# Up products of a routed expert layer with the weights as the stationary operand

## The chip, the cores and the metric

One core of one Trainium2 chip. The metric is the device time of one execution in microseconds. A profiled execution also gives a span, from the first to the last instruction; all rows below are of that execution.

## What is computed

Input x is 4096 tokens (8 x 512) of 256 numbers. Three blocks follow each other, and the first and third have the same form and weights:

```
x = x + 0.5 * ffn(layernorm(x))
x = x + attention(layernorm(x))        # top-8 earlier tokens, gelu, per sequence of 512
x = x + 0.5 * ffn(layernorm(x))

ffn: scores over 8 experts -> softmax -> best 2 of 8, their weights made to sum to 1
     expert e:  (silu(h @ w1[e].T) * (h @ w3[e].T)) @ w2[e].T      # 256 -> 512 -> 256
```

## The kernel before

**Tiles of tokens.** A router ranks each token within its two experts, GpSimd scatters the normalised rows to a buffer in HBM (`hs`) ordered by expert, and the layer runs over 71 tiles of 128 rows, 142 for both layers. A tile belongs to one expert, whose number is read from a table into a register ("which", L1116), since it depends on the data. Rows and weights are split into a high and a low fp16 part, and a product is the sum of three (high x high, high x low, low x high).

**One tile, in order.** "load" (L986) is a DMA transpose from HBM that puts the 256 inner numbers on the partitions (`HT`, 3 buffers). "up" (L1117 to L1128) makes two products of 128 tokens x 512, w = 0 (w1) and w = 1 (w3), each in one PSUM bank with the tokens on the partitions: `HT` is the stationary side, 512 columns of the weights move, six matmuls for each product. "tanh" (ScalarE, L1256) is silu of the first into `TH` (2 buffers), "gate" (VectorE, L1650) multiplies by the second, "high" (ScalarE, L1265) and "glow" (VectorE, L1656) split the result into its fp16 parts in `GP` (3 buffers). Tokens are still on the partitions there, and "down" needs the 512 inner numbers on them, so "gt" (SyncE, L1003) is a DMA transpose from `GP` to `GH` (3 buffers). The third buffers of `GP` and `GH` lie in slot 25 of the weights' tensor `W`, so rows of the trace call them t_W. "down" (L1129 to L1140) is twelve matmuls with `GH` stationary and 256 columns of w2 moving; "evict" (ScalarE, L1272) and "store" (SyncE, L1011) bring its 128 x 256 to HBM. Later GpSimd gathers each token's two rows ("fetch", L936) and VectorE adds them ("join", L1665).

**What sets the order.** `make_plan` (L290) is a list scheduler that runs when the program is built. Each kind of step has an engine and a cost (`STAGE`, L103) and a priority offset (`EASE`, `EARLY`, `HEAD`, `TAIL`); the resulting single order is followed by every engine. Eight attention batches of 512 tokens stand between the layers, and their steps are interleaved with tiles of both layers. `PARTS` and `KNOWN` (L24, L26) tell after how many token tiles of routing a partial table of expert tiles is made: 8 and 32 in the first layer, 12, 20 and 32 in the second. A gather of a token tile needs the stores of all expert tiles up to `last_tile` (L266).

The lines of the up and down products that the rows below name:

```
for db in range(2):
    for k, (hl, wl) in enumerate(((0, 0), (0, 1), (1, 0))):
        t = eng.matmul(B[b][:], HT[n % 3][:, (2 * hl + db) * 128:(2 * hl + db) * 128 + 128],
                       W16[:, bass.ds(expert[n] * 4096 + (db * 2048 + wl * 1024 + w * 512), 512)], ...)
for fb in range(4):
    for k, (gl, wl) in enumerate(((0, 0), (0, 1), (1, 0))):
        t = eng.matmul(B[b][:, 0:256], GH[n % 3][:, gl, fb * 128:fb * 128 + 128],
                       W16[:, bass.ds(expert[n] * 2048 + (W2OFF + wl * 1024 + fb * 256), 256)], ...)
```

Of the kernel before, what the change touches and what calls it, by code (L numbers as in the profile page):

```python
# [23 lines left out]
PARTS = (((0, 8), (1, 8), (1, 12), (1, 16), (1, 20), (1, 24), (1, 28), (1, 32)),  # L24
         ((0, 12), (0, 20), (1, 20), (1, 24), (1, 28), (1, 30), (1, 31), (1, 32)))
KNOWN = ((8, 32), (12, 20, 32))  # L26

# [62 lines left out]
class Want:  # L90
# [22 lines left out]
    "scatter": ("POOL", 2.35, 2.5), "count": ("PE", 0.2, 0), "table": ("DVE", 3.6, 0), "ypos": ("DVE", 4.8, 0),  # L113
    "zero": ("POOL", 0.5, 0), "pads": ("SP", 9.0, 2.5), "load": ("SP", 1.25, 2.2), "which": ("PE", 0.05, 0), "up": ("PE", 1.3, 0),
    "tanh": ("ACT", 0.6, 0), "gate": ("DVE", 0.66, 0), "high": ("ACT", 0.53, 0), "glow": ("DVE", 0.61, 0),
    "gt": ("SP", 1.27, 2.4), "down": ("PE", 1.32, 0), "evict": ("ACT", 0.27, 0), "store": ("SP", 0.6, 2.0),
    "fetch": ("POOL", 2.3, 2.8), "join": ("DVE", 0.93, 0), "ht": ("SP", 1.4, 3.2), "qk": ("PE", 1.3, 0),
    "qkout": ("ACT", 0.5, 0), "qklow": ("DVE", 0.65, 0), "sim": ("PE", 0.0, 0), "sco": ("PE", 0.0, 0),
# [8 lines left out]

DMA = {"load": 0.8, "gt": 1.6, "turn": 1.6, "ht": 3.2, "pt": 0.4, "store": 0.35, "fetch": 0.85, "scatter": 0.85, "out": 0.35}

EASE = {
    "fetch": 0.67, "join": 0.06, "stats": 2.9, "aggr": 1, "root": 1.46, "shift": 1.26, "normal": 0.6, "nhi": 0,
    "low": 2.79, "ht": -0.1, "qk": 0.67, "qkout": 3.45, "qklow": 0.63, "sim": 0.54, "sco": 0.28, "top": 2,
    "veil": 0.03, "mask": 1.99, "exp": -0.28, "mix": 1.94, "phi": 0.95, "plo": 0.76, "pt": 4.24, "msg": 0.6,
    "blend": 0.77, "affine": -0.19, "gelu": 0.52, "resid": 4.99, "turn": 1.73, "score": 0.6, "rcopy": 2.01,
    "rtop": 1, "rsel": -0.01, "rexp": -1.5, "rweight": 2.73, "rank": 0.05, "rpos": 2, "scatter": -1.5, "out":
    -0.66, "count": 0.95, "table": 0.2, "zero": 1.29, "pads": -0.11, "ypos": -0.41, "sum": -0.14, "scale":
    -0.38, "small": 0.44, "heads": 2, "wh": -0.47, "wl": 0.21, "gain": -0.49, "mixed": 3, "minus": -0.65,
    "expo": -0.91, "plus": 1.2, "loga": 1.2, "factors": 2.18, "load": -0.11, "which": 0, "up": 0.09, "down":
    -0.01, "tanh": 0.3, "gate": 0.43, "high": 0.44, "glow": 0.41, "gt": 0.3, "evict": -0.14, "store": 0.68}  # L140
EARLY = {
    "stats": 0.6, "aggr": 0.87, "root": -0.4, "shift": 0.43, "normal": -0.89, "nhi": 1, "low": 0.81, "flip":
    -0.12, "flop": -0.16, "score": 0.74, "rcopy": 0.53, "rtop": 0.06, "rsel": 0.3, "rexp": -1.19, "rweight":
    -0.09, "rank": 0.48, "rpos": 0, "scatter": -1.5}
HEAD = {
    "load": 0.34, "which": 0, "up": 0.38, "down": 0.16, "tanh": 0.7, "gate": 0.08, "high": 4.52, "glow": 0.6,
    "gt": 0, "evict": 4.53, "store": -0.61}
TAIL = {
    "fetch": -0, "join": -0.42, "load": 0.5, "which": 0.77, "up": 0, "down": 0, "tanh": 0, "gate": 1.81, "high":
    3.34, "glow": 0.89, "gt": -0.14, "evict": -0.79, "store": 3}  # L150
NORM = ("stats", "aggr", "root", "shift", "normal", "nhi", "low", "turn", "score", "flip", "flop")
HOP = 0.22
LAG = 3
PS = 1

TWO = 80

# [132 lines left out]
def make_plan():  # L290
# [48 lines left out]
    def scalars():  # L339
        yield Want("mixed", (), (("up", (10, 0)),))  # L340
        yield Want("minus", ())
        yield Want("expo", ())
        yield Want("plus", ())
        yield Want("loga", ())
        yield Want("factors", ())
# [163 lines left out]
    def tile(kind, key, after=(), **more):  # L509
        return Want(kind, key, after, chain=False, **more)  # L510

    def loads():
        for n, (L, j) in enumerate(seq):
            k = table_for(L, j)
            use["tab", n] = k
            known = (L, KNOWN[L][k])
            r = router_at(*known)
            after = (("table", (L, k)), ("scatter", r + (7 if L == 0 else 3,)))
            after += (("pads", (L,)),) if KNOWN[L][k] == NT else ()
            yield tile("load", (n,), after + ((("up", (n - 3, 1)),) if n >= 3 else ()))  # L520

    def whiches():
        for n, (L, j) in enumerate(seq):
            yield tile("which", (n,), (("table", (L, table_for(L, j))),) + ((("up", (n - 1, 1)),) if n else ()))
# [6 lines left out]
    def downs():  # L531
        for n in range(N):
            yield tile("down", (n,), (("gt", (n,)), ("wl", (23,))), takes=((("y", n), ys if n < TWO else ys2, n, 1),))

# [9 lines left out]
    def highs():  # L544
        for n in range(N):
            yield tile("high", (n,), (("gate", (n,)), ("wl", (15 if n < 2 else 23,))) + ((("gt", (n - LAG,)),) if n >= LAG else ()))

    def glows():
        for n in range(N):
            yield tile("glow", (n,), (("high", (n,)),))  # L550

    def turned():
        for n in range(N):
            yield tile("gt", (n,), (("glow", (n,)),) + ((("down", (n - LAG,)),) if n >= LAG else ()))

# [5 lines left out]
    def stores():  # L561
        for n in range(N):
            yield tile("store", (n,), (("evict", (n,)),))

    P.run([prepare(), final(), first_routers(), tables(0), tables(1), sums(), scales(), split(), split2(),
           scalars(), loads(), whiches(), ups(), downs(), tanhs(), gates(), highs(), glows(), turned(),
           evicts(), stores()])
# [3 lines left out]
def macaron_kernel(nc, x_d, wk_d, wqk_d, gw_d, gain_d, bias_d, lg_d, out_d, hs_d, ys_d):  # L571
    P, seq = make_plan()
    use, nth = P.use, P.nth
    with ExitStack() as ctx:
# [94 lines left out]
        wqs = [SIM[0][:, 64 * i:64 * i + 64].bitcast(F16).rearrange("p (a b) -> p a b", a=2) for i in range(2)]  # L669
        GP = [sb(f"gp{i}", [128, 2, 512], F16) for i in range(2)]  # L670
        GH = [sb(f"gh{i}", [128, 2, 512], F16) for i in range(2)]
        GP.append(W[:, 25, 0:512].bitcast(F16).rearrange("p (a b) -> p a b", a=2))
        GH.append(W[:, 25, 512:1024].bitcast(F16).rearrange("p (a b) -> p a b", a=2))
        YO = [W[:, 24, D * i:D * i + D] for i in range(3)]
# [12 lines left out]
        d_ph = [sem(f"d_ph{i}") for i in range(2)]  # L687
        d_gt = [sem(f"d_gt{i}") for i in range(3)]
        d_g = [[sem(f"d_g{i}{h}") for h in range(2)] for i in range(6)]
# [266 lines left out]
        def _(eng):  # L956
# [8 lines left out]
            for kind, key in P.order:  # L965
# [22 lines left out]
                elif kind == "pads":  # L988
# [5 lines left out]
                    for i in range(8):  # L994
                        row = eng.value_load(PADI[0:1, i:i + 1], min_val=0, max_val=SPARE - 128)
                        eng.dma_start(hs_d[L][bass.ds(row, 128), :], zrow).then_inc(d_pad, 16)
                elif kind == "gt":
                    n, = key
                    e.wait_ge(s_gl, n + 1)
                    if n >= 3:  # L1000
                        e.wait_ge(s_y, n - 2)
                    e.wait_ge(s_wl, 24)
                    eng.dma_start(GH[n % 3][:, :, :].rearrange("p a (b c) -> p (a b) c", c=128),  # L1003
                                  GP[n % 3][:, :, :].rearrange("p a b -> p (a b)"),
                                  transpose=True).then_inc(d_gt[n % 3], 16)
                elif kind == "store":
# [34 lines left out]
        def _(eng):  # L1041
            e = Eng(eng)
            expert = {}
            for kind, key in P.order:
# [72 lines left out]
                elif kind == "up":  # L1117
# [4 lines left out]
                    e.wait_ge(free[b], turn)  # L1122
                    for db in range(2):
                        for k, (hl, wl) in enumerate(((0, 0), (0, 1), (1, 0))):
                            t = eng.matmul(B[b][:], HT[n % 3][:, (2 * hl + db) * 128:(2 * hl + db) * 128 + 128],  # L1125
                                           W16[:, bass.ds(expert[n] * 4096 + (db * 2048 + wl * 1024 + w * 512), 512)],
                                           start=db == 0 and k == 0, stop=db == 1 and k == 2)
                    t.then_inc(s_x3 if w else s_x1, 1)  # L1128
                elif kind == "down":  # L1129
                    n, = key  # L1130
                    e.wait_ge(d_gt[n % 3], 16 * (n // 3 + 1))
                    e.wait_ge(s_wl, 24)
# [61 lines left out]
        def _(eng):  # L1194
# [4 lines left out]
            for kind, key in P.order:  # L1199
# [57 lines left out]
                elif kind == "high":  # L1257
                    n, = key
                    b, turn, _ = use["x", n, 1]
                    e.wait_ge(free[b], turn + 1)  # L1260
                    if n == 2:
                        e.wait_ge(s_wl, 24)
                    if n >= 3:
                        e.wait_ge(d_gt[n % 3], 16 * (n // 3))
                    eng.activation(GP[n % 3][:, 0, :], TH[n % 2][:], ACT.Copy).then_inc(s_gh, 1)  # L1265
                elif kind == "evict":
# [55 lines left out]
        def _(eng):  # L1322
# [21 lines left out]
            for kind, key in P.order:  # L1344
# [307 lines left out]
                elif kind == "glow":  # L1652
                    n, = key
                    th, gp = TH[n % 2], GP[n % 3]
                    e.wait_ge(s_gh, n + 1)
                    eng.tensor_tensor(gp[:, 1, :], th[:], gp[:, 0, :], ALU.subtract).then_inc(s_gl, 1)  # L1656
                elif kind == "join":
# [120 lines left out]
```

## Time and profile before

| | |
|---|---|
| time, median of 3 runs | 1013.96 us (1002.34 to 1165.29) |
| profiled execution: its own time, span | 1015.91 us, 1014.2 us |
| granted TensorE clock, mean | 0.891 |
| PE (matmuls) busy | 751.1 us, 74% |
| PEld (weight loads) busy | 442.9 us, 44% |
| DVE (VectorE) busy | 580.1 us, 57% |
| ACT (ScalarE) busy | 517.1 us, 51% |
| POOL (GpSimd) busy | 346.8 us, 34% |
| hardware DMA queue of SyncE | 99.22 MB, 48.7% of 16 engines' span |

PE is the matmuls and PEld the loads of the stationary side, which overlap them. A letter q behind an engine is its sequencer: waits, register work and DMA issues, none of which count as busy. A matmul's duration in the rows includes its way through the array, so matmuls in a stream overlap, and their pace is read from starts.

### The profile page before, as it was taken

The page shows a single profiled execution, that of the slowest core. Times are in us where ns is not written, and L with a number is a line of the kernel's source. Part 1 is how long each engine was busy: PE and PEld are TensorE (multiplying, and loading weights), DVE is VectorE, ACT ScalarE, POOL GpSimd, SP SyncE. Part 2 cuts the span into 40 slices and gives each one's busy share as a digit, 9 for nine tenths or more (in the row PEclk, how much of TensorE's full clock was granted, in tenths as well). Part 3 has the DMA queues.
Part 4 walks back from the last instruction along what each step waited for, and adds up shares of the span by engine and source line. Part 5 has one row for each costly group of instructions (what it writes and reads, how often), then busy time and mean ns, then how long its engine had stood idle before and what let it go on. Part 6 is the DMA issues. An engine that isn't in the chain of part 4 may idle for free.

```text
span 1014.2 us, 17647 instructions
## 1 busy us (share of the span) xinstructions
PE 751.1 (74%) x4673; PEld 442.9 (44%) x4673; DVE 580.1 (57%) x1655; ACT 517.1 (51%) x957; POOL 346.8 (34%) x372
## 2 busy tenths in 40 slices
PE   1642654998889876887878797879896898558982
PEld 0531322554445543544545454445553454234542
DVE  5456953532367764776958586777565232134445
ACT  3527832332449863867767585769542333123321
POOL 2454581000341337153543626251411000623443
PEclk9665677999999988898989899899998999879996
DMA  9821145555685467576776777575967656647887
GB/s 357 366 79 52 63 139 131 116 110 115 146 161 101 104 146 157 100 150 142 144 151 123 166 124 160 119 151 112 172 137 166 117 110 120 144 100 167 174 194 193
DMA packets 321833, 146.50 MB, mean 144 GB/s; under 512 B 289616, under 2 KB 310736, under 8 KB 320976
## 3 DMA queue, kind: packets, MB, share of 16 engines
q1 hardware_dynamic: 308592, 99.22, 48.7%
q0 software_dynamic: 12288, 33.57, 11.8%
q10 hardware_dynamic: 864, 12.58, 3.0%
q8 instruction: 48, 0.79, 0.4%
q14 instruction: 41, 0.34, 0.1%
HBM read 33.89 MB, written 41.94 MB: 75 GB/s over the span
## 4 chain that ended last, share of the span: by engine, by line
SPq 23%; PE 22%; DMA 13%; DVE 12%; issue 11%; another core or an unknown queue 10%; ACT 8%; POOL 1%; ACTq 0%; POOLq 0%; DVEq 0%
PE B L1125 11%; SPq L986 7%; PE B L1137 7%; DMA t_gh<-t_gp 5%; SPq L1003 4%; SPq L979 4%; DMA t_hta<-t_s 4%; SPq L1011 3%; SPq L1028 2%; DMA t_W<-t_W 2%; DVE t_th L1650 2%; DVE t_W L1425 2%; PE B L1150 2%; ACT t_hp L1225 1%
## 5 line engine op out<-in xcount | busy, mean ns | idle before, releaser
L1125 PE MATMUL B<-t_W,t_ht 128*128 x1704 | 418.0, 392 | 59.8 <-ACT t_th L1256 26.6
L1125 PEld LDWEIGHTS B<-t_W,t_ht 128*128 128x128 f16 x1704 | 170.3, 100 | 249.4 <-issue 100.1
L1650 DVE SCALAR_TENSOR_TENSOR t_th<-B,t_K,t_th 128x512 f32<-128x512 f32 x142 | 106.1, 748 | 169.3 <-PE B L1125 92.2
L1137 PE MATMUL B<-t_W,t_gh 128*128 x1140 | 149.9, 283 | 35.1 <-DMA t_gh<-t_gp 18.7
L936 POOL DMA_INDIRECT t_hp<-ys,t_POSY x64 | 62.4, 974 | 282.8 <-DMA ys<-t_W 203.7
L915 POOL DMA_INDIRECT hs<-t_s,t_POS x112 | 120.9, 1080 | 98.5 <-DVE t_POS L1553 69.7
L1137 PEld LDWEIGHTS B<-t_W,t_gh 128*128 128x128 f16 x1140 | 112.3, 101 | 76.6 <-issue 49.8
L1256 ACT ACTIVATE t_th<-B,t_K 128x512 f32<-128x512 f32 x142 | 96.8, 684 | 87.3 <-PE B L1125 56.1
L1272 ACT ACTIVATE t_W<-B 128x256 f32<-128x256 f32 x142 | 52.9, 376 | 131.9 <-PE B L1137 84.7
L1265 ACT ACTIVATE t_gp<-t_th 128x512 f16<-128x512 f32 x95 | 59.2, 624 | 82.3 <-DVE t_th L1650 55.7
L1656 DVE TENSOR_TENSOR t_gp<-t_th,t_gp 128x512 f16<-128x512 f32 x95 | 66.9, 704 | 49.2 <-ACT t_gp L1265 47.6
L1137 PE MATMUL B<-t_W 128*128 x564 | 76.2, 288 | 23.3 <-DMA t_W<-t_W 18.9
L1137 PEld LDWEIGHTS B<-t_W 128*128 128x128 f16 x564 | 57.2, 103 | 44.2 <-issue 30.0
L945 POOL TENSOR_TENSOR t_hp<-t_hp,t_W 128x256 f32<-128x256 f32 x32 | 25.8, 807 | 147.4 <-DVE t_hp L1726 147.2
L936 POOL DMA_INDIRECT t_s<-ys,t_POSY x64 | 62.1, 970 | 19.5 <-issue 19.5
L907 POOL TENSOR_TENSOR t_ve<-t_ve,t_mhalf 128x4 f32<-128x4 f32 x24 | 26.2, 1094 | 102.8 <-DVE t_ve L1465 99.9
L1164 PE MATMUL B<-t_hta 128*128 128x128 f16 (+3 forms) x192 | 36.6, 333 | 28.6 <-issue 17.6
L1225 ACT ACTIVATE t_hp<-t_X,t_ve 128x256 f32<-128x256 f32 x96 | 49.6, 589 | 13.0 <-DVE t_ve L1471 12.9
L1656 DVE TENSOR_TENSOR t_W<-t_th,t_W 128x512 f16<-128x512 f32 x47 | 32.5, 691 | 34.5 <-ACT t_W L1265 34.4
L1265 ACT ACTIVATE t_W<-t_th 128x512 f16<-128x512 f32 x47 | 29.3, 623 | 36.1 <-DVE t_th L1650 28.1
L1256 ACT ACT_TABLE_LOAD x33 | 42.3, 1283 | 2.8 <-DVE t_gp L1656 1.2
L1688 DVE MAX8 t_at<-B 128x8 f32<-128x128 f32 (+3 forms) x32 | 15.8, 494 | 41.5 <-remote 36.5
(196 smaller groups left out, 926.7 us busy)
## 6 DMA issues: line engine op xcount, KB each, us to landing
ys<-t_W SPq DMA_DIRECT2D x142, 128.0 KB
t_W<-wk ACTq DMA_DIRECT2D x6, 2048.0 KB, 14.9
t_X<-x SPq DMA_DIRECT2D x8, 512.0 KB, 7.4
out<-t_X SPq DMA_DIRECT2D x7, 512.0 KB
hs<-t_ph SPq DMA_DIRECT2D x18, 128.0 KB
t_ht<-hs SPq DMA_TRANSPOSE x142
hs<-t_s,t_POS POOLq DMA_INDIRECT x112
t_gh<-t_gp SPq DMA_TRANSPOSE x95
```

What stands on the lines that cost most here:

```text
L915: eng.indirect_dma_start(hs_d[L], bass.IndirectOffsetOnAxis(ap=POS[:, k, t:t + 1], axis=0), S16[slot][:, j % 4, :], None).then_inc(d_sc[sl ...
L936: eng.indirect_dma_start(yg[:, k, :], None, ys_d[L][0:128 * last + 128, :], bass.IndirectOffsetOnAxis(ap=POSY[:, k, tile:tile + 1], axis=0 ...
L979: row = eng.value_load(tab[j:j + 1, 1:2], min_val=0, max_val=SPARE)
L986: eng.dma_start(HT[n % 3][:].rearrange("p (a b) -> p a b", a=4), hs_d[L][bass.ds(row, 128), :], transpose=True).then_inc(d_in[n % 3], 16)
L1125: t = eng.matmul(B[b][:], HT[n % 3][:, (2 * hl + db) * 128:(2 * hl + db) * 128 + 128], W16[:, bass.ds(expert[n] * 4096 + (db * 2048 + wl * ...
L1137: t = eng.matmul(B[b][:, 0:256], GH[n % 3][:, gl, fb * 128:fb * 128 + 128], W16[:, bass.ds(expert[n] * 2048 + (W2OFF + wl * 1024 + fb * 25 ...
L1225: eng.activation(hp[:, j, :], X[:, t0 + j, :], ACT.Identity, bias=ve[:, 2, j:j + 1], scale=ve[:, 1, j:j + 1]).then_inc(s_hp, 1)
L1256: eng.activation(TH[n % 2][:], B[b][:], ACT.Silu, scale=K[:, 0:1]).then_inc(free[b], 1)
L1265: eng.activation(GP[n % 3][:, 0, :], TH[n % 2][:], ACT.Copy).then_inc(s_gh, 1)
L1272: eng.activation(YO[n % 3], B[b][:, 0:256], ACT.Copy).then_inc(free[b], 1)
L1650: eng.scalar_tensor_tensor(out=th[:], in0=B[b1][:], scalar=K[:, 7:8], in1=th[:], op0=ALU.mult, op1=ALU.mult).then_inc(free[b1], 1)
L1656: eng.tensor_tensor(gp[:, 1, :], th[:], gp[:, 0, :], ALU.subtract).then_inc(s_gl, 1)
```

## The change

The matmuls of "up" swap their sides: 128 columns of the weights are stationary and the 128 tokens of `HT` move, once for each of four blocks fb of the 512 inner numbers, into 128 columns of the same bank. A product is 24 matmuls. Its result has the inner number (within the block) on the partitions and block and token along the free side. The element-wise steps stay as they are, on 128 x 512. "high" and "glow" write `GH` directly, "gt" and `GP` go, "down" waits for "glow", and "high" waits for "down" three tiles before; two of the three `GH` buffers lie in slot 25 of `W`, so every "high" waits until the weights are split. In the planner the costs of up and ht, the priority offsets and `TWO` are new, and the second layer's partial tables come after 16 and 24 token tiles.

```diff
-         ((0, 12), (0, 20), (1, 20), (1, 24), (1, 28), (1, 30), (1, 31), (1, 32)))
-KNOWN = ((8, 32), (12, 20, 32))
+         ((0, 16), (0, 24), (1, 24), (1, 28), (1, 30), (1, 31), (1, 32)))
+KNOWN = ((8, 32), (16, 24, 32))
...
-    "up": ("PE", 1.3, 0),
+    "up": ("PE", 1.42, 0),
-    "gt": ("SP", 1.27, 2.4),
-    "ht": ("SP", 1.4, 3.2),
+    "ht": ("SP", 3.1, 2.9),
...
-TWO = 80
+TWO = 60
...
-            yield tile("down", (n,), (("gt", (n,)), ("wl", (23,))), takes=(...))
+            yield tile("down", (n,), (("glow", (n,)), ("wl", (23,))), takes=(...))
...
-            yield tile("high", (n,), (("gate", (n,)), ("wl", (15 if n < 2 else 23,))) + ((("gt", (n - LAG,)),) if n >= LAG else ()))
+            yield tile("high", (n,), (("gate", (n,)), ("wl", (23,))) + ((("down", (n - LAG,)),) if n >= LAG else ()))
...
-                elif kind == "gt":
-                    n, = key
-                    e.wait_ge(s_gl, n + 1)
-                    if n >= 3:
-                        e.wait_ge(s_y, n - 2)
-                    e.wait_ge(s_wl, 24)
-                    eng.dma_start(GH[n % 3][:, :, :].rearrange("p a (b c) -> p (a b) c", c=128),
-                                  GP[n % 3][:, :, :].rearrange("p a b -> p (a b)"),
-                                  transpose=True).then_inc(d_gt[n % 3], 16)
...
-                    for db in range(2):
-                        for k, (hl, wl) in enumerate(((0, 0), (0, 1), (1, 0))):
-                            t = eng.matmul(B[b][:], HT[n % 3][:, (2 * hl + db) * 128:(2 * hl + db) * 128 + 128],
-                                           W16[:, bass.ds(expert[n] * 4096 + (db * 2048 + wl * 1024 + w * 512), 512)],
-                                           start=db == 0 and k == 0, stop=db == 1 and k == 2)
+                    for fb in range(4):
+                        for db in range(2):
+                            for k, (hl, wl) in enumerate(((0, 0), (1, 0), (0, 1))):
+                                c = db * 2048 + wl * 1024 + w * 512 + fb * 128
+                                t = eng.matmul(B[b][:, 128 * fb:128 * fb + 128],
+                                               W16[:, bass.ds(expert[n] * 4096 + c, 128)],
+                                               HT[n % 3][:, (2 * hl + db) * 128:(2 * hl + db) * 128 + 128],
+                                               start=db == 0 and k == 0, stop=db == 1 and k == 2)
...
-                    e.wait_ge(d_gt[n % 3], 16 * (n // 3 + 1))
+                    e.wait_ge(s_gl, n + 1)
...
-                    if n == 2:
-                        e.wait_ge(s_wl, 24)
+                    e.wait_ge(s_wl, 24)
                     if n >= 3:
-                        e.wait_ge(d_gt[n % 3], 16 * (n // 3))
-                    eng.activation(GP[n % 3][:, 0, :], TH[n % 2][:], ACT.Copy).then_inc(s_gh, 1)
+                        e.wait_ge(s_y, n - 2)
+                    eng.activation(GH[n % 3][:, 0, :], TH[n % 2][:], ACT.Copy).then_inc(s_gh, 1)
```

## Rows read from the trace of the kernel before

**Rows 1.** Page, 40 slices of the span: PE's busy tenths, granted clock.

```profile
PE   1642654998889876887878797879896898558982
...
PEclk9665677999999988898989899899998999879996
```

**Rows 2.** Groups of PE by shape: busy us, mean ns of one, idle before.

```profile
L1125 PE MATMUL B<-t_W,t_ht 128*128 x1704 | 418.0, 392 | 59.8 <-ACT t_th L1256 26.6 <-issue 13.4 <-DMA t_ht<-hs 11.7
```

**Rows 3.** Timeline of PE in a steady stretch: start us, us, line, count.

```profile
935.14 2.75 PE L1125 MATMUL B<-t_W,t_ht 128*128 x12
937.73 1.47 PE L1137 MATMUL B<-t_W 128*128 x12
939.04 2.75 PE L1125 MATMUL B<-t_W,t_ht 128*128 x12
```

**Rows 4.** Windows, up matmuls alone: PE and PEld busy (count), clock, DMA, GB/s.

```profile
117.00:175.50 58.50, 26.70 (x97) 10.43 (x98) 0.76 0.47 128
175.50:297.80 122.30, 70.14 (x301) 29.48 (x300) 0.99 0.62 128
297.80:744.80 447.00, 189.34 (x780) 76.73 (x781) 0.95 0.68 137
744.80:875.30 130.50, 71.99 (x301) 30.22 (x302) 0.95 0.66 134
875.30:902.60 27.30, 5.57 (x12) 1.34 (x12) 0.56 0.41 108
902.60:983.30 80.70, 51.47 (x205) 21.05 (x206) 0.94 0.76 167
983.30:1014.20 30.90, 2.74 (x12) 1.06 (x11) 0.68 0.77 196
```

**Rows 5.** Windows, all instructions: PE, PEld, DVE, ACT, POOL busy, clock, DMA.

```profile
297.80:744.80 447.00, 371.83 (x2329) 221.05 (x2330) 316.59 (x945) 314.91 (x600) 176.54 (x183) 0.95 0.68 137
```

**Rows 6.** Lines L1125 and L1137, sequencer: count, ns min/median/max, first and last start.

```profile
L1125 PEldq FUSED_REGOPS  x1136: 5/46/708, 116.9 to 982.4; - x190
...
L1137 PEldq FUSED_REGOPS  x1136: 46/46/60, 145.2 to 997.1; - x190
```

**Rows 7.** The same lines, about 288.7 to 290.5 us alone.

```profile
L1137 PEldq FUSED_REGOPS  x8: 46/46/60, 288.7 to 289.6; - x8
...
L1125 PEldq FUSED_REGOPS  x5: 46/46/46, 290.0 to 290.5; - x5
```

**Rows 8.** Windows, down matmuls alone, from the first after an idle stretch.

```profile
288.84:288.96 0.12, 0.12 (x1) 0.09 (x1) 1.00 0.98 314
288.84:288.97 0.13, 0.13 (x2) 0.10 (x2) 1.00 0.93 292
```

**Rows 9.** Lines L1116 (one tile) and the helper of waits: PE's sequencer.

```profile
L1116 PEldq TENSOR_LOAD <-t_tab x1: 313/313/313, 930.6 to 930.6; - x1
...
L1116 PEldq SEQ_ASSERT  x1: 18/18/18, 931.2 to 931.2; - x1
...
L57 PEldq EVENT_SEMAPHORE  x355: 51/51/51, 11.6 to 995.3; - x178
```

**Rows 10.** Timeline of PE: attention's matmuls with 128 columns.

```profile
302.96 0.50 PE L1164 MATMUL B<-t_hta 128*128 128x128 f16 x6
303.30 0.22 PE L1167 MATMUL B<-t_maskb,t_identb 128*128 128x128 bf16 x1
```

**Rows 11.** Line L1003, the gate's transposes: one issue, and who waited for them.

```profile
L1003 SPq DMA_TRANSPOSE t_gh<-t_gp x95: 1012/1256/2778, 138.9 to 993.1; - x95
...
  PE B L1137: 37.6, 21
```

**Rows 12.** Timeline of PE in the tail: one of the last down products.

```profile
992.13 2.74 PE L1137 MATMUL B<-t_W,t_gh 128*128 x12 [1.93 <-DMA t_gh<-t_gp]
```

**Rows 13.** Timeline of PE while gathers run: one up matmul.

```profile
877.37 0.38 PE L1125 MATMUL B<-t_W,t_ht 128*128 x1 [1.03 <-issue]
```

**Rows 14.** Timeline of PE early: 128-column matmuls (granted clock near half).

```profile
58.23 4.45 PE L1064 MATMUL B<-t_W 128*128 128x128 bf16 x40
```

More of the change, by code:

```diff
@@ L113 @@
     "scatter": ("POOL", 2.35, 2.5), "count": ("PE", 0.2, 0), "table": ("DVE", 3.6, 0), "ypos": ("DVE", 4.8, 0),
-    "zero": ("POOL", 0.5, 0), "pads": ("SP", 9.0, 2.5), "load": ("SP", 1.25, 2.2), "which": ("PE", 0.05, 0), "up": ("PE", 1.3, 0),
+    "zero": ("POOL", 0.5, 0), "pads": ("SP", 9.0, 2.5), "load": ("SP", 1.25, 2.2), "which": ("PE", 0.05, 0), "up": ("PE", 1.42, 0),
     "tanh": ("ACT", 0.6, 0), "gate": ("DVE", 0.66, 0), "high": ("ACT", 0.53, 0), "glow": ("DVE", 0.61, 0),
-    "gt": ("SP", 1.27, 2.4), "down": ("PE", 1.32, 0), "evict": ("ACT", 0.27, 0), "store": ("SP", 0.6, 2.0),
-    "fetch": ("POOL", 2.3, 2.8), "join": ("DVE", 0.93, 0), "ht": ("SP", 1.4, 3.2), "qk": ("PE", 1.3, 0),
+    "down": ("PE", 1.32, 0), "evict": ("ACT", 0.27, 0), "store": ("SP", 0.6, 2.0),
+    "fetch": ("POOL", 2.3, 2.8), "join": ("DVE", 0.93, 0), "ht": ("SP", 3.1, 2.9), "qk": ("PE", 1.3, 0),
     "qkout": ("ACT", 0.5, 0), "qklow": ("DVE", 0.65, 0), "sim": ("PE", 0.0, 0), "sco": ("PE", 0.0, 0),
@@ L126 @@
 RELOAD = 1.35
-DMA = {"load": 0.8, "gt": 1.6, "turn": 1.6, "ht": 3.2, "pt": 0.4, "store": 0.35, "fetch": 0.85, "scatter": 0.85, "out": 0.35}
+DMA = {"load": 0.8, "turn": 1.6, "ht": 3.2, "pt": 0.4, "store": 0.35, "fetch": 0.85, "scatter": 0.85, "out": 0.35}
 EASE = {
[L132 to L140, printed above, removed]
@@ new lines @@
+    "fetch": 0, "join": 0.56, "stats": 0.8, "aggr": 0.93, "root": 0.82, "shift": 1.4, "normal": 0.31, "nhi":
+    -0.14, "low": 0.67, "ht": -0.68, "qk": 0.34, "qkout": 0.3, "qklow": 0.3, "sim": 0.37, "sco": 0.3, "top":
+    -0.01, "veil": -0.31, "mask": 2.45, "exp": -0.46, "mix": 4.39, "phi": 0.72, "plo": 1.15, "pt": 2.14, "msg":
+    0.37, "blend": 0.71, "affine": -1.34, "gelu": -0.47, "resid": 0.63, "turn": 0.54, "score": 0, "rcopy": 0.69,
+    "rtop": 0.35, "rsel": -0.03, "rexp": -0.93, "rweight": 0.11, "rank": 0.4, "rpos": 1, "scatter": -1.5, "out":
@@ L141 @@
+    4.56, "count": 0.22, "table": -0.42, "zero": 0.57, "pads": -0.7, "ypos": -1.22, "sum": 0.09, "scale": 0.03,
+    "small": 1.53, "heads": 4.36, "wh": 1.24, "wl": -0.16, "gain": 3, "mixed": 0.6, "minus": -0.43, "expo":
+    0.87, "plus": -0.6, "loga": 0.61, "factors": -0.43, "load": -0.1, "which": 0.03, "up": 0.11, "down": -0.04,
+    "tanh": -0.57, "gate": 0.61, "high": -0.04, "glow": 4.27, "evict": -0.43, "store": -1.09}
 EARLY = {
-    "stats": 0.6, "aggr": 0.87, "root": -0.4, "shift": 0.43, "normal": -0.89, "nhi": 1, "low": 0.81, "flip":
@@ L143 @@
-    -0.12, "flop": -0.16, "score": 0.74, "rcopy": 0.53, "rtop": 0.06, "rsel": 0.3, "rexp": -1.19, "rweight":
-    -0.09, "rank": 0.48, "rpos": 0, "scatter": -1.5}
+    "stats": -0.15, "aggr": 0.04, "root": 0.67, "shift": 0.11, "normal": 0.8, "nhi": 1.26, "low": -0.35, "flip":
+    0.12, "flop": 3, "score": 0.22, "rcopy": 0.6, "rtop": 0.15, "rsel": 3.2, "rexp": 0.57, "rweight": -0.71,
+    "rank": 0.86, "rpos": 0.3, "scatter": 0.37}
 HEAD = {
-    "load": 0.34, "which": 0, "up": 0.38, "down": 0.16, "tanh": 0.7, "gate": 0.08, "high": 4.52, "glow": 0.6,
@@ L147 @@
-    "gt": 0, "evict": 4.53, "store": -0.61}
+    "load": -0.27, "which": 0.32, "up": -0.09, "down": -0.07, "tanh": 1.53, "gate": -0.28, "high": 5, "glow":
+    0.74, "evict": 3.2, "store": 1}
 TAIL = {
-    "fetch": -0, "join": -0.42, "load": 0.5, "which": 0.77, "up": 0, "down": 0, "tanh": 0, "gate": 1.81, "high":
-    3.34, "glow": 0.89, "gt": -0.14, "evict": -0.79, "store": 3}
+    "fetch": 3.55, "join": 0.29, "load": 1.98, "which": -0.08, "up": 4.14, "down": 0, "tanh": 0.73, "gate": 1.8,
+    "high": -0.03, "glow": 0.29, "evict": 0.2, "store": 0.62}
@@ L532, in downs @@
         for n in range(N):
-            yield tile("down", (n,), (("gt", (n,)), ("wl", (23,))), takes=((("y", n), ys if n < TWO else ys2, n, 1),))
+            yield tile("down", (n,), (("glow", (n,)), ("wl", (23,))), takes=((("y", n), ys if n < TWO else ys2, n, 1),))
     def tanhs():
@@ L550, in glows @@
             yield tile("glow", (n,), (("high", (n,)),))
-    def turned():
-        for n in range(N):
-            yield tile("gt", (n,), (("glow", (n,)),) + ((("down", (n - LAG,)),) if n >= LAG else ()))
     def evicts():
@@ L565, in make_plan @@
     P.run([prepare(), final(), first_routers(), tables(0), tables(1), sums(), scales(), split(), split2(),
-           scalars(), loads(), whiches(), ups(), downs(), tanhs(), gates(), highs(), glows(), turned(),
+           scalars(), loads(), whiches(), ups(), downs(), tanhs(), gates(), highs(), glows(),
            evicts(), stores()])
@@ L669, in macaron_kernel @@
         wqs = [SIM[0][:, 64 * i:64 * i + 64].bitcast(F16).rearrange("p (a b) -> p a b", a=2) for i in range(2)]
[L670 to L673, printed above, removed]
+        GH = [sb("gh0", [128, 2, 512], F16)]
+        GH += [W[:, 25, 512 * i:512 * i + 512].bitcast(F16).rearrange("p (a b) -> p a b", a=2) for i in range(2)]
         YO = [W[:, 24, D * i:D * i + D] for i in range(3)]
@@ L687, in macaron_kernel @@
         d_ph = [sem(f"d_ph{i}") for i in range(2)]
-        d_gt = [sem(f"d_gt{i}") for i in range(3)]
         d_g = [[sem(f"d_g{i}{h}") for h in range(2)] for i in range(6)]
@@ L1653, in _ @@
                     n, = key
-                    th, gp = TH[n % 2], GP[n % 3]
+                    th, gh = TH[n % 2], GH[n % 3]
                     e.wait_ge(s_gh, n + 1)
-                    eng.tensor_tensor(gp[:, 1, :], th[:], gp[:, 0, :], ALU.subtract).then_inc(s_gl, 1)
+                    eng.tensor_tensor(gh[:, 1, :], th[:], gh[:, 0, :], ALU.subtract).then_inc(s_gl, 1)
                 elif kind == "join":
```

## The prediction

> **What bounds the kernel now.** I read the 40 slices first, then PE's groups, one steady stretch of the timeline, the count of up products by stretch, and last PE's sequencer. The slices [rows 1] show PE at seven tenths to nine from about the sixth slice on, with the granted clock near its upper level (2.4 GHz) nearly everywhere there. PE's largest group is the up product, 1704 matmuls of 392 ns in 142 tiles, twelve in each [rows 2]. Where nothing disturbs it, a tile takes 939.04 - 935.14 = 3.90 us: 2.59 us for its twelve up matmuls (216 ns each, 512 columns) and 1.31 us for its twelve down matmuls (109 ns each, 256 columns) [rows 3]. That is PE's own pace, but only the best stretches reach it. I cut the span at starts of tiles; the counts of up matmuls divided by twelve give 8, 25, 65, 25, 1 and 17 tiles (a matmul that straddles a cut counts twice, and the last tile stands in the last row), so a tile takes 7.3, 4.89, 6.88, 5.22, 27.3 and 4.75 us [rows 4]. In the long third stretch, where attention runs between the tiles, PE is busy 372 of 447 us [rows 5]. So the kernel is near PE's pace where there are only expert tiles, and waits for chains elsewhere.
>
> The next resource to look at is PE's sequencer, which the groups do not count as busy. The weights' address holds the expert's number, a register, so each distinct address is computed by one register instruction (FUSED_REGOPS) ahead of its matmul. The trace has 1136 for the up products and 1136 for the down products: 8 and 8 a tile [rows 6]. The code agrees: up has 2 halves of D x 2 parts of the weight x 2 products = 8 distinct offsets, down 4 x 2 = 8; the third matmul of three uses an address again. One lasts 46 ns, but they do not follow each other at 46 ns. Eight of the down product start between 288.7 and 289.6 us, 0.9/7 = 0.13 us apart; five of the up product between 290.0 and 290.5, 0.5/4 = 0.125 us apart [rows 7]. Between two of them stand one or two matmuls by turns and the step stays the same, so the register instruction sets it. PE feels it: after an idle stretch the second down matmul starts between 288.96 and 288.97, that is 0.12 to 0.13 us after the first at 288.84, where the steady step is 0.109 [rows 8]. I take 0.125 us for each address. Today it is hidden: 16 x 0.125 = 2.0 us, plus the load of the expert's number, 0.6 us from 930.6 to the check at 931.2, and two or three waits of 51 ns each (355 in 142 tiles, attention's included) with their dispatch, in all 0.25 us [rows 9], are 2.85 us a tile beside 3.90 us of matmuls.
>
> **The change part by part.** *Up.* 12 matmuls of 512 columns become 48 of 128. Columns stay the same (6144). Static 128-column matmuls of attention run six in 303.30 - 302.96 = 0.34 us, 57 ns each [rows 10], so the array needs 48 x 0.057 = 2.74 us for 2.59: 0.15 us a tile more, 21 us over 142 tiles if nothing else bound.
>
> (The Trainium skill, TensorE: Matmul & The Clock Gate, Back-to-back issue gap, has about 81 ns for each pair of weight load and matmul at 128 columns in a sustained stream. By it the up part would take 48 x 0.081 = 3.9 us; the row of 57 ns disagrees, but is a run of only six. It is weighed as a rival below.)
>
> *Addresses.* The weights are now the stationary side and are cut in 4 blocks of 128, so a tile has 2 x 2 x 2 x 4 = 32 distinct up offsets for 8. The two matmuls with the high part of a weight share one, as the loop has them side by side. So each three matmuls need two register instructions: 0.25 us of sequencer for 0.171 us of array. The sequencer's tile becomes 40 x 0.125 + 0.6 + 0.25 = 5.85 us, against 2.74 + 1.31 = 4.05 us of the array. What hid the addresses (216 ns matmuls, of which the queue ahead of the array held many) is gone; I expect the sequencer to become the bound wherever tiles follow each other faster than 5.85 us. No weight load with a register address exists in this trace. Bounds: if such a load cost the sequencer nothing (the addresses hidden as now), the tile is 4.05 us; if each matmul cost a step of 0.125, (48 + 12) x 0.125 + 0.85 = 8.35 us. The nearest rows are those of the matmuls with register addresses, and by them I take 5.85.
>
> *The transposes of the gate.* 142 go, of 1.256 us issue each on SP [rows 11], 178 us of SP's queue and their DMA traffic. PE waited 37.6 us for them, 21 times [rows 11]. Below, I count this as gone in the stretches that are raised to 5.85 us (a slower PE would not have met these waits). What is late next is the sequencer. In the tail it is a real gain: the last downs wait for it one after another (1.93 us before the one at 992.13) [rows 12]; I take 4 us, between 2 and 8.
>
> *Waits that change place.* high now waits for down n-3 rather than a transpose; behind it on ScalarE stand silu and eviction, but down n-3 lies two tiles back: nothing. For the first two tiles high also waits until all weights are split. ScalarE and the two TH buffers then hold tiles 2 to 4 back; the first stretch has 8 tiles in 58.5 us where 8 x 5.85 = 46.8 would do, so 11.7 us of cover; I take 0, at most +12. The second layer's tables come after 16 and 24 tiles rather than 12 and 20; its first tiles lie in the middle of the attention stretch, among other tiles: 0, at most one tile's 7 us. VectorE and ScalarE do the same instructions in the same shapes.
>
> *Sum.* Second stretch 25 x 5.85 - 122.3 = +24. Fourth: 25 x 5.85 - 130.5 = +16. Sixth: 17 x 5.85 - 80.7 = +19. Third: 65 x 5.85 = 380 of 447 us for tiles; the remaining 67 must hold attention's own instructions on the sequencer and the waits in order behind which it stands. PE is idle 75 us there now; between 0 (slack absorbs all) and +60 (most waits stay and nothing is ahead in the queue), I take +20. First and fifth 0, tail -4. Together +75: span 1014.2 + 75 = 1089, and with 1.7 us around it (1015.9 against 1014.2) 1091 us. The profiled execution lies 0.2% above the median of 1014.0, so no correction. With the ends of the unknowns (third stretch, start, tables, fifth stretch -24 to +15) the likeliest case spans 1045 to 1160.
>
> **Rivals.** *The addresses stay hidden (faster).* If loads with register addresses are taken in ahead, a tile is 4.05 us. For it: the 0.125 us was seen only ahead of moving operands. Against: it is the sequencer's step, whichever instruction follows. Price: -37.6 us of waits for the gate, some -15 by less DMA, +21 of array: about 985, between 955 and 1005. Decides if more than 24 of the 32 addresses vanish behind matmuls.
>
> *The array takes longer for 128-wide pairs (no change).* If a long stream goes at a slower step than the row of six, an array tile lies between 4.05 and 5.85 us without the sequencer binding: the gain of 38 us is paid back, about 1010. (By the skill's 81 ns, 3.9 + 1.31 = 5.2 us.) It matters only if the addresses are hidden.
>
> *Slack swallows it (no change).* The sequencer binds, but the third stretch gains from lighter DMA what the others lose, and the fifth stretch, 27.3 us for one tile while gathers run and up matmuls come one by one, 1.03 us of idle time before one of 0.38 [rows 13], closes by 24: 1091 - 20 - 24 - 20 = 1027. The gathers themselves stay.
>
> *The clock falls.* With the array a third idle in each up product, the lower level (1.2 GHz) might be granted. 40 matmuls of 128 columns at a low clock take 4.45 us, 0.107 each with the last one's tail off [rows 14]; a tile is then 48 x 0.107 + 2 x 1.31 = 7.8 us, and 67 tiles cost 130 more: 1220. Against: now the level stays up in stretches with 15% of idle time.
>
> **Chances.** Forecast 0.71; hidden addresses 0.12; slower array without sequencer 0.03; slack 0.06; clock 0.08. 2% (about 20 us) is what a measurement can tell here. Slower than that (over 1034): 0.69 of the forecast, the clock, and 0.03 of slack, 0.80. Within 2%: 0.08. Faster: 0.12. The range 1025 to 1190 leaves out the hidden addresses, half of the clock and a little more.
>
> **What would show it.** Right: 40 register instructions of the up and down lines a tile, 0.125 us apart; up matmuls in threes per 0.25 us at the full clock; tiles near 5.85 us where they took 4.75 to 5.2; PE waiting for "issue", no longer for the gate. Wrong: up products of 24 matmuls in about 1.4 us with tiles near 4.1, or a granted clock near half in the tile stretches.

## The result, and the profile after

The changed kernel takes 1201.15 us (median of 10 runs, 1190.16 to 1206.06) against 1012.92: 1.191 times the time before, interval 1.184 to 1.197. That is slower, as forecast, but by 188 us and not by 75; it lies outside the range. The profiled execution took 1203.54 us with a span of 1201.8 us.

Page of the changed kernel: its span, PE's busy time and the granted clock in 40 slices.

```profile
span 1201.8 us, 30853 instructions
...
PE 933.4 (78%) x9784; PEld 737.1 (61%) x9784; DVE 579.4 (48%) x1652; ACT 527.0 (44%) x960; POOL 340.0 (28%) x372
...
PEclk9756669999889897998989998999998999968878
```

PE has twice the matmuls and looks busier than before, though it computes the same columns: a short matmul is listed with 216 ns or more (the line's own view below), while its neighbour starts some 60 ns later. The mean clock is where it was, 0.892 for 0.891. Timeline of PE in a steady stretch (start us, us, line, count):

```profile
973.35 4.19 PE L1111 MATMUL B<-t_ht,t_W 128*128 128x128 f16 x48 [0.38 <-issue]
977.59 1.50 PE L1124 MATMUL B<-t_W,t_gh 128*128 x12
979.49 4.33 PE L1111 MATMUL B<-t_ht,t_W 128*128 128x128 f16 x48 [0.40 <-issue]
```

Three numbers answer to [rows 3]. A tile takes 979.49 - 973.35 = 6.14 us for 3.90. Its up product takes 977.59 - 973.35 = 4.24 us for 2.59. And in front of the up products shown PE stands 0.4 us for "issue", where it had no gap. The line's own view answers to [rows 6]:

```profile
L1111 PE MATMUL B<-t_ht,t_W x6816: 216/227/314, 103.9 to 1182.9; 128*128 128x128 f16 x195
L1111 PEldq FUSED_REGOPS  x4544: 3/46/690, 103.8 to 1182.8; - x198
```

4544 address instructions are 32 a tile, for 8. The seven that start between 973.4 and 974.1 us lie 0.7/6 = 0.12 us apart:

```profile
L1111 PEldq FUSED_REGOPS  x7: 46/46/46, 973.4 to 974.1; - x7
```

What PE waited for, the longest:

```profile
PE B L1111 <- issue: 115.0, 169, 2.5
PE B L1124 <- issue: 35.7, 45, 5.4
```

No wait for the gate's data is among PE's longest any more ("down" waits 2.5 us in all for VectorE's part of it); PE waits for its own sequencer. The stretches, cut at the same tiles (0, 8, 33, 98, 123, 124, 141) as in [rows 4], up matmuls alone:

```profile
103.90:187.70 83.80, 35.29 (x384) 29.04 (x385) 0.73 0.27 83
187.70:353.80 166.10, 106.84 (x1200) 85.56 (x1200) 0.95 0.24 59
353.80:862.30 508.50, 255.94 (x3121) 211.21 (x3121) 0.93 0.37 86
862.30:1022.70 160.40, 106.72 (x1201) 84.11 (x1201) 0.98 0.25 65
1022.70:1028.80 6.10, 4.16 (x48) 3.33 (x48) 1.00 0.17 46
1028.80:1178.70 149.90, 78.09 (x817) 61.58 (x818) 0.82 0.34 97
1178.70:1201.80 23.10, 4.34 (x48) 3.29 (x48) 0.82 0.38 127
```

Every stretch of many tiles is longer; the fifth (6.1 us for 27.3) and the last (23.1 for 30.9) are shorter. The one before the last is too long for a tile of 6.14 us: 17 tiles would need 104. Inside it, 24 gathers of GpSimd follow each other from 1050.46 to 1080.4 us, and PE's timeline there answers to [rows 13]:

```profile
1050.46 0.99 POOL L929 DMA_INDIRECT t_hp<-ys,t_POSY  x1 [140.08 <-DMA ys<-t_W]
...
1057.67 0.22 PE L1111 MATMUL B<-t_ht,t_W 128*128 128x128 f16 x1 [0.52 <-issue]
1059.08 0.27 PE L1111 MATMUL B<-t_ht,t_W 128*128 128x128 f16 x2 [1.19 <-issue]
1060.50 0.32 PE L1111 MATMUL B<-t_ht,t_W 128*128 128x128 f16 x2 [1.15 <-issue]
1062.63 0.37 PE L1111 MATMUL B<-t_ht,t_W 128*128 128x128 f16 x2 [1.81 <-issue]
...
1070.33 0.29 PE L1111 MATMUL B<-t_ht,t_W 128*128 128x128 f16 x1 [1.14 <-issue]
```

Starts mostly lie some 0.7, 1.4 or 2.1 us apart: 1059.08 - 1057.67 = 1.41, 1060.50 - 1059.08 = 1.42, 1062.63 - 1060.50 = 2.13. I call such a time a slow spell. It begins some 6 us after the first gather of the row, and ends some 4 us after the last. Before, such a spell delayed six long matmuls; now it meets 48 short ones a tile. Short rows of gathers show the same. First the kernel before, with a row of eight gathers from 938 us, then the changed kernel, with one from 1098 us:

```profile
945.53 1.42 PE L1137 MATMUL B<-t_W,t_gh 128*128 x9
948.18 0.27 PE L1137 MATMUL B<-t_W,t_gh 128*128 x1 [1.23 <-issue]
949.59 0.38 PE L1137 MATMUL B<-t_W,t_gh 128*128 x2 [1.13 <-issue]
```

```profile
1104.43 0.22 PE L1111 MATMUL B<-t_ht,t_W 128*128 128x128 f16 x1 [0.35 <-issue]
1105.15 0.27 PE L1111 MATMUL B<-t_ht,t_W 128*128 128x128 f16 x2 [0.51 <-issue]
1106.56 0.28 PE L1111 MATMUL B<-t_ht,t_W 128*128 128x128 f16 x2 [1.14 <-issue]
1108.00 0.27 PE L1111 MATMUL B<-t_ht,t_W 128*128 128x128 f16 x2 [1.15 <-issue]
1109.41 2.83 PE L1111 MATMUL B<-t_ht,t_W 128*128 128x128 f16 x25 [1.14 <-issue]
```

PE loses 1.23 + 1.13 = 2.4 us there, and here 0.35 + 0.51 + 1.14 + 1.15 + 1.14 = 4.3 us. To count the spells, take neighbouring matmuls of one up product whose starts lie more than 0.5 us apart, and call each a gap: the trace of the kernel before has 5, that of the changed kernel 102. Less the normal step, they add up to 5 and 108 us.

### The profile page after: what moved, and what is told of

It is laid out like the page before. It is cut to its first block, busy times and chain, and to the rows that moved or that the text cites. A ratio compares the mean times of both kernels' runs of the same rounds, so it can differ in the third digit from the quotient of the medians.

```text
span 1201.8 us, 30853 instructions
## 1 busy us (share of the span) xinstructions
PE 933.4 (78%) x9784; PEld 737.1 (61%) x9784; DVE 579.4 (48%) x1652; ACT 527.0 (44%) x960; POOL 340.0 (28%) x372
## 4 chain that ended last, share of the span: by engine, by line
PE 72%; issue 16%; POOL 3%; DVE 3%; ACT 2%; another core or an unknown queue 2%; DMA 1%; ACTq 0%; SPq 0%; POOLq 0%; DVEq 0%
PE B L1111 46%; PE B L1124 17%; POOL hs L908 3%; PE B L1176 3%; PE B L1151 2%; PE B L1137 2%; DMA t_X<-x 1%; ACT t_ph L1229 0%; ACT t_W L1193 0%; PE B L1073 0%; PE B L1061 0%; PE B L1163 0%; POOL t_ve L900 0%; ACT t_hp L1212 0%
## 5 line engine op out<-in xcount | busy, mean ns | idle before, releaser
L1111 PE MATMUL B<-t_ht,t_W 128*128 128x128 f16 x6816 | 591.4, 229 | 116.8 <-issue 115.0
L1111 PEld LDWEIGHTS B<-t_ht,t_W 128*128 x6816 | 478.2, 100 | 229.1 <-issue 151.7
L1124 PE MATMUL B<-t_W 128*128 x1128 | 149.4, 282 | 22.2 <-issue 20.1
L1124 PEld LDWEIGHTS B<-t_W 128*128 128x128 f16 x1128 | 106.0, 100 | 54.1 <-issue 31.9
L1642 DVE TENSOR_TENSOR t_W<-t_th,t_W 128x512 f16<-128x512 f32 x94 | 65.3, 697 | 59.5 <-ACT t_W L1251 57.2
L1124 PE MATMUL B<-t_W,t_gh 128*128 x576 | 78.3, 288 | 18.6 <-issue 15.6
L1124 PEld LDWEIGHTS B<-t_W,t_gh 128*128 128x128 f16 x576 | 55.3, 102 | 35.7 <-issue 23.2
L929 POOL DMA_INDIRECT t_s<-ys,t_POSY x64 | 61.8, 966 | 27.3 <-issue 18.9
L1642 DVE TENSOR_TENSOR t_gh<-t_th,t_gh 128x512 f16<-128x512 f32 x48 | 33.2, 691 | 27.0 <-ACT t_gh L1251 26.9
L1464 DVE TENSOR_TENSOR t_s<-t_hp,t_s 128x256 f16<-128x256 f32 x88 | 36.6, 468 | 11.3 <-ACT t_s L1222 11.3
L1411 DVE SCALAR_TENSOR_TENSOR t_W<-t_W,t_SC 128x1024 f16<-128x1024 f32 x24 | 30.1, 1276 | 15.7 <-ACT t_W L1193 15.7
```

Source lines behind the costliest of these rows:

```text
L929: eng.indirect_dma_start(yg[:, k, :], None, ys_d[L][0:128 * last + 128, :], bass.IndirectOffsetOnAxis(ap=POSY[:, k, tile:tile + 1], axis=0 ...
L1111: t = eng.matmul(B[b][:, 128 * fb:128 * fb + 128], W16[:, bass.ds(expert[n] * 4096 + c, 128)], HT[n % 3][:, (2 * hl + db) * 128:(2 * hl + ...
L1464: eng.tensor_tensor(s16[:, j, 256:512], hp[:, j, :], s16[:, j, 0:256], ALU.subtract).then_inc(s_lo, 1)
L1642: eng.tensor_tensor(gh[:, 1, :], th[:], gh[:, 0, :], ALU.subtract).then_inc(s_gl, 1)
```

## The experiments

The kernel before drifted with the chip (medians 1012.9 to 1027.5), so ratios to the kernel before on the same chip are compared.

**Constant addresses.** (Leaves out the choice of the expert in up.)

```diff
-                                               W16[:, bass.ds(expert[n] * 4096 + c, 128)],
+                                               W16[:, c:c + 128],
```

> The changed kernel with a constant address in place of the expert's in the up products (the choice of the expert is left out of up; 48 matmuls of 128 columns a tile stay, 8 address instructions a tile for down stay). Theory A, the sequencer's address work sets the tile: a tile in a steady stretch falls from 6.14 us to between 4.05 and 4.4 us, and the time to about 1000 us (970 to 1050). Rival, the array is slow in a long stream of 128-column pairs: the tile stays above 5 us and the time above 1080. Rival, the plan and the new waits are to blame: the tile is short, but the time stays above 1100 us.

1039.67 us, one run, ratio 1039.67/1024.2 = 1.015 without an interval. Its timeline in a steady stretch:

```profile
835.57 2.84 PE L1111 MATMUL B<-t_ht,t_W 128*128 128x128 f16 x48
838.25 1.47 PE L1124 MATMUL B<-t_W 128*128 x12
839.56 2.62 PE L1111 MATMUL B<-t_ht,t_W 128*128 128x128 f16 x44
```

A tile is 3.99 us, just under the range expected, the gap in front of up is gone, and 48 matmuls take 2.68 us, 56 ns each. So the address work, and nothing else in the change, makes the tile long. The 81 ns of the Trainium skill (TensorE: Matmul & The Clock Gate, Back-to-back issue gap) do not hold in this stream of 48 pairs.

**The cut alone, sides kept.** The kernel before, up in four blocks of 128 columns:

```diff
+                    for fb in range(4):
...
+                                t = eng.matmul(B[b][:, 128 * fb:128 * fb + 128],
+                                               HT[n % 3][:, (2 * hl + db) * 128:(2 * hl + db) * 128 + 128],
+                                               W16[:, bass.ds(expert[n] * 4096 + c, 128)],
```

> The kernel before, its sides and its transposes of the gate kept, with each up product cut into 128-column matmuls: 48 matmuls and 32 up addresses a tile, as in the changed kernel. Theory A: as slow as the changed kernel, 1150 to 1240 us, steady tiles of 5.9 to 6.3 us. Rival, the swapped sides (a weight load whose address is a register) cost the time: 1010 to 1060 us, tiles below 4.6 us.

1218.1 us, one run, ratio 1.189 without an interval: as slow as the change. Two starts of up in its timeline and the line's address instructions:

```profile
324.94 4.31 PE L1127 MATMUL B<-t_W,t_ht 128*128 x48 [0.30 <-issue]
...
331.07 3.23 PE L1127 MATMUL B<-t_W,t_ht 128*128 x33 [0.30 <-issue]
```

```profile
L1127 PEldq FUSED_REGOPS  x4544: 3/46/771, 117.5 to 1192.5; - x198
```

6.13 us a tile with the old sides. Which operand has the register address makes no difference; how many addresses there are does. This kernel still has the gate's transposes and the old plan: where the sequencer is the bound, leaving them out gained nothing that shows (1.189 and 1.191).

**Half the addresses.** (The low part of the weights is left out of up; its place is taken by the high part.)

```diff
-                                c = db * 2048 + wl * 1024 + w * 512 + fb * 128
+                                c = db * 2048 + w * 512 + fb * 128
```

> The changed kernel with the address of the weights' high part used for the low part too (the low part is left out of up): 48 matmuls and all weight loads with register addresses stay, 16 address instructions a tile for up instead of 32. Theory A, the time goes by the count of address instructions: a steady tile is 6.14 - 16 x 0.124 = 4.15 us (to 4.4), the time within 2% of that with constant addresses, 1020 to 1060 us. Rival, a weight load with a register address is itself slow: tiles above 5 us, 1110 us or more.

1062.23 us, ratio 1.035 (1.030 to 1.041). Just over the 2% that I allowed above the constant addresses (1062.2 against 1060 at most), but the tile is as expected, 872.10 - 867.98 = 4.12 us:

```profile
867.98 2.85 PE L1111 MATMUL B<-t_ht,t_W 128*128 128x128 f16 x48
...
872.10 2.85 PE L1111 MATMUL B<-t_ht,t_W 128*128 128x128 f16 x48
```

The line's address instructions are half as many:

```profile
L1111 PEldq FUSED_REGOPS  x2272: 46/46/46, 104.5 to 1039.6; - x190
```

The first 16 addresses more cost 2 points (from the single run at 1.015), the last 16 cost 16 points (1.191 - 1.035): the cost sets in where the sequencer's sum passes the array's 4 us. A weight load with a register address is not slow in itself.

**No transposition at all, old up.** The changed kernel with the 512-column up products of before (leaves out the transposition of the gate).

```diff
-                    for fb in range(4):
-                        for db in range(2):
-                            for k, (hl, wl) in enumerate(((0, 0), (1, 0), (0, 1))):
...
+                    for db in range(2):
+                        for k, (hl, wl) in enumerate(((0, 0), (0, 1), (1, 0))):
+                            t = eng.matmul(B[b][:], HT[n % 3][:, (2 * hl + db) * 128:(2 * hl + db) * 128 + 128],
```

> The changed kernel with the up products of the kernel before (512 columns, 8 addresses a tile) and no transposition of the gate at all (down multiplies the gate as it lies; that transposition is left out). It is what the removal of the transposes and the new plan are worth by themselves. By the waits of PE in the kernel before (38 us for the gate's transposes), 960 to 990 us against 1013 before; if the transposes were hidden, or the new plan loses what they gave, 1005 to 1030 us.

974.4 us, ratio 0.949 (0.944 to 0.955). What the change set out to remove is worth 5%, with the new plan in it; how much of the 5% is the plan's was not tried.

**Pacing the gathers.** GpSimd waits for the last token tile's gathers to land before it issues the next two; first in the changed kernel, then in the kernel before.

```diff
+                    if paced:
+                        e.wait_ge(*paced[-1])
+                    paced.append((sem_g, v))
```

> The changed kernel, with GpSimd waiting for one token tile's two gathers to land before it issues the next two; all else kept. Theory B, a good part of what the forecast lacked is PE's sequencer being slowed to some 0.7 us an instruction while gathers queue up: those stalls (some 110 us of address gaps over 0.4 us in the changed kernel) go, and the time falls to 1100 to 1140 us. Rival C, the lacking part is waits of the attention stretch and the new order: 1180 us or more.

> The kernel before with the same pacing of gathers. Theory B: it has the same slow spells, though it feels them less; the 24 us gap in the last third closes and the time falls to 970 to 1000 us. Rival C: 1005 us or more, as later gathers hold back the joins.

Changed kernel: 1168.58 us, ratio 1.141 (1.131 to 1.152), a gain of 5 points, between the two theories' numbers. Gaps in its up products fall from 102 to 41. Kernel before: 1020.89 us, ratio 0.998 (0.993 to 1.003): no gain, as rival C had it, though its up products have no such gap left. In both the last gathers, now one pair in 4 to 5 us, stretch the tail. From the start of the last tile to the end it is 57 us for 23 in the changed kernel and 77 for 31 in the kernel before, while all ahead of it is 1108.9 us for 1178.7 and 943.8 for 983.3.

**Less pacing, kernel before.** One kernel lets two token tiles' gathers be under way (`paced[-2]`); one paces to one tile in the first layer and in the second layer's first 12 token tiles only.

```diff
+                    if len(paced) >= 1 and (L == 0 or tile < 12):
+                        e.wait_ge(*paced[-1])
```

> The kernel before, GpSimd waiting with a token tile's two gathers for those of the tile before the last, so that four gathers can be under way. If slow spells need more than four gathers queued (they begin 5 to 6 us into a burst), they stay away and the tail is not stretched by the pacing: 970 to 1000 us. If four are enough to bring them, no gain: 1005 to 1030 us.

> The kernel before, paced to two gathers under way in the first layer and for the first 12 token tiles of the second, as the full pacing gained 39 us in the stretches up to there and lost 46 in the tail. Theory B: 965 to 995 us, faster than the kernel before by 2 to 5%. Rival: the work held back only meets the same spells in the later bursts, 1005 us or more.

The first: 1006.51 us with runs from 981 to 1008 and no interval; inconclusive. The second: 995.23 us, ratio 0.971 (0.966 to 0.976). It computes everything, and has the lowest median of such kernels in this study, 3% ahead of the kernel before and 18% ahead of the changed one. Most of the gain lies between tiles 33 and 98 (428.1 us for 447.0), where neither trace has a gap in an up product; what it comes from there was not tried.

**The same partial pacing on three others:** constant addresses, the changed kernel, and old up without transposition.

> The kernel with 128-column up matmuls and constant up addresses (the choice of the expert left out), with gathers paced in the first layer and for the first 12 token tiles of the second. Theory B2: what the cut into 128 columns cost without address work (1.015 of the kernel before, against 0.949 with 512 columns) is the slow spells, which take some 0.7 us from each instruction, and a tile has four times the up matmuls; with fewer spells the ratio falls to 0.94 to 0.975. Rival: it is the array's or the queue's pace on 128 columns, and the ratio stays at 0.995 or more.

> The changed kernel with the same partial pacing. Theory B2: the spells cost it 50 to 80 us that do not come back in the tail, ratio 1.11 to 1.14. Theory A: the address work stays, so it does not come below 1.09.

> The kernel with 512-column up matmuls and no transposition of the gate (left out), with the same partial pacing. Theory B2: it has few instructions to lose in a spell, so the pacing gives it less than it gives the 128-column kernels, 0.92 to 0.945 against 0.949 without it. Rival: pacing is worth the same 5% to each, 0.90 or less.

Constant addresses: 1014.48 us, ratio 0.996 (0.992 to 1.001), for 1.015. Changed kernel: 1150.56 us, ratio 1.129 (1.118 to 1.139), for 1.191. Old up without transposition: 987.41 us, ratio 0.969 (0.960 to 0.978), for 0.949: it loses, which neither expectation had. What it loses lies from tile 124 to 141 (132 us for 115), where its trace has an unpaced row of 34 gathers. So the gain does not simply go by the number of PE's instructions: 6.2 points for the changed kernel and 1.9 for constant addresses, but 2.9 for the kernel before and -2.0 for old up. Constant addresses stayed above B2's 0.975. That does not clear the spells, as the pacing thinned them only in part: the gaps in up fall from 105 (107 us) to 47 (45 us) with constant addresses, and old up has 6 (11 us) without and 5 (10 us) with pacing. The two spans lie 1037.9 - 972.8 = 65 us apart without and 1013.8 - 986.6 = 27 us with it, so much of the 6.6 points between them goes as the gaps go; the share was not measured by itself. PE's idle time for "issue" ahead of up, constant addresses without and with pacing:

```profile
PE B L1111 <- issue: 93.6, 121, 2.5
```

```profile
PE B L1115 <- issue: 41.0, 61, 1.8
```

41 us are left, for 15.6 with 512 columns; 24.4 of them lie ahead of 852 us, so the unpaced gathers of the last part do not make them all. The changed kernel's stretches with pacing (tiles 8 to 33, 33 to 98, 98 to 123, 124 to 141):

```profile
190.80:346.20 155.40, 105.01 (x1201) 83.29 (x1201) 1.00 0.27 62
346.20:816.20 470.00, 248.21 (x3120) 208.26 (x3120) 0.96 0.41 93
816.20:980.60 164.40, 108.39 (x1200) 85.66 (x1200) 0.96 0.23 63
...
986.80:1128.70 141.90, 73.37 (x816) 57.89 (x816) 0.87 0.38 102
```

## Why the prediction was wrong in size

**The sequencer as the bound: right.** 32 address instructions a tile, 0.12 us apart, matmuls in threes, tiles above the array's pace, PE waiting for "issue" and not for the gate. Constant addresses, half of them, and the old sides with all of them show it three ways.

**Its tile: 5.85 forecast, 6.14 measured.** The term for the load of the expert's number and the waits was too small by some 0.3 us: I summed their own durations and left out steps between them. In the tile at 973 us, 0.97 us pass from the last address of down (972.28) to the first of up (973.25). In the 67 tiles of the three stretches priced by the tile this is 0.29 x 67 = 19 us.

**The sum by stretches: the failing step.** Differences to before in us:

| tiles | forecast | changed kernel | with partial pacing |
|---|---|---|---|
| up to 8 | 0 | +12 | +15 |
| 8 to 33 | +24 | +44 | +33 |
| 33 to 98 | +20 | +61 | +23 |
| 98 to 123 | +16 | +30 | +34 |
| 123 to 141 | +19 | +48 | +40 |
| tail | -4 | -8 | -8 |
| sum | +75 | +188 | +138 |

The step reads "The gathers themselves stay", and with it "First and fifth 0": I let a slow spell cost after the change what it cost before. It holds up instruction by instruction, though, and a tile has four times the up matmuls and loads. [Rows 13] had shown it: one matmul in 1.4 us. The fifth stretch did close, by 21 us, as the slack rival had it; but the row of 24 gathers only moved on into the sixth. The gaps, counted as above in up and down, and a tile of 6.14 us make up the stretches of expert tiles: 25 x 6.14 + 10 = 164 us of 166.1, 25 x 6.14 + 6 = 159 of 160.4, and 18 x 6.14 + 46 = 156 of 156.0 from tile 123 to 141. Another 44 us of gaps lie in the attention stretch, which took 41 us more than forecast. With partial pacing 14 us of these are left and the stretch comes to 470.0 us, where 447 + 20 was forecast; that fits slack which absorbs the sequencer's time and lacked only the spells. Of the 188 - 75 = 113 us that the forecast lacked, the tile makes 19; the gaps, 120 us in up and down for 13 before, are enough for the rest. Pacing brings 188 down to 138 by span, with 50 us of gaps in up left of 108; it does not remove the bursts of the last part.

**The start: at its upper end.** "I take 0, at most +12": tile 8 begins 187.7 - 175.5 = 12 us later. Gaps in up and down make up 14 us there, in spells at 118 and 154 us while GpSimd issues its scatters; the kernel before has none there. That the spells make the 12 us is likely, but neither they nor the new wait for the split weights nor the slow tile was tried by itself; with constant addresses tile 8 begins at 180.7 us.

**The array and the transposes.** Cutting to 128 columns was priced at +21 us; from 0.949 to 1.015 (one run) it is 6.6 points, some 67 us, though the steady tile is 3.99 us for 3.90. The gaps of the slow spells are 107 us in the one and 11 in the other; whether a shorter matmul also costs by leaving less time queued ahead of the array is not shown. The gain from the transposes was priced at 38 + 15 us in the rival, and is 5.1 points, some 51, with the plan's part in it. The addresses then add 17.6 points (1.191 - 1.015), some 178 us. In ratios -5.1 + 6.6 + 17.6 = 19.1. These prices hold for this order of steps only: cut first, with the transposes kept, all 18.9 points come at once and the rest of the change adds 0.2.

**The rivals.** Hidden addresses: fell, and even constant ones do not give its 985 us but 1.5% more than before. Slower array in a long stream: fell, 56 ns. Slack: fell. Clock: fell; 0.95 to 0.98 where tiles follow each other. From tile 124 to 141 it was 0.82, for 0.94 before; there the spells leave PE idle.

What stays open is what in the chip slows PE's instructions while gathers queue up, and how the 5% divides between transposes and plan.

## What to carry to other kernels

Where an operand's address holds a register, count the distinct addresses: each takes PE's sequencer 0.12 us here, and cutting a product into more pieces multiplies them even if the array's columns stay the same. Look for what already holds up the sequencer, and price it by the instruction: in a slow spell here a matmul started each 0.7 to 2.1 us, whether it was long or short. That long matmuls queued ahead bridge part of a spell is likely from the two short rows above, but was not tried by itself. Long rows of gathers can slow engines that have nothing to do with them; a wait between them was worth 3% to the kernel before, and where it reached the tail it took the gain back.

## What the runs showed of the hardware that was not expected

While GpSimd issued gathers one after another, PE's matmuls started 0.7, 1.4 or 2.1 us apart instead of 0.06 to 0.12, from some 6 us after the first gather until some 4 us after the last (1056.9 to 1084.3 us for gathers from 1050.5 to 1080.4). ScalarE started nothing from 1056.24 to 1084.36 us, though its input was long there: the silu at the end of this time reads the first 24 matmuls of the up product that began at 1053.49 and had 32 done by 1056.5.

```profile
1084.36 0.69 ACT L1243 ACTIVATE t_th<-B,t_K 128x512 f32<-128x512 f32 x1 [27.74 <-remote]
```

SyncE's queue had nothing between 1056.65 and 1084.66 us either, but it may have waited for PE. Spacing the gathers thinned the gaps in up from 102 to 41 (full) and 55 (partial) in the changed kernel, from 105 to 47 with constant addresses, and from 5 to none in the kernel before, whose down products however went from 6 gaps to 11 with the partial pacing; old up without transposes kept 5 of 6. So in the kernels with many gaps the spells go with the rows of gathers, and not with PE's own stream.
